# Moving the mean square and the variance, another order of the beginning, and deeper rings of gathered rows and results

## Chip, cores and metric

One core of a Trainium2 chip runs the whole kernel as one program with an instruction stream for each engine: TensorE (PE), VectorE (DVE), ScalarE (ACT), GpSimd (POOL) and SyncE (SP, which here only issues DMAs). The metric is the device time of one execution in microseconds; lower is better.

## What is computed

The input x is 16 sequences of 1024 tokens with 256 features. The output is `x + attn(xn) + ffn(xn)`, where `xn = layernorm(x)`.

- The first branch is a phase memory. `key = xn Wk' + bk`, `query = xn Wq' + bq`, `value = xn Wv' + bv`; the phases are `tanh(key Wkp' + bkp) * phase_scale` and the same of the query. `value*cos(key_phase)` and `value*sin(key_phase)` are summed cumulatively within chunks of 64 tokens; `retrieved = mem_real*cos(query_phase) + mem_imag*sin(query_phase)`, divided by 16, is layer-normalised (gain, bias), multiplied by Wo, and `bo` and xn are added.
- The second branch is a mixture of 8 experts. Router logits `sigmoid(xn Wr')` choose for each sequence and expert the best 128 of the 1024 tokens. Those rows are gathered; q, k, v come from the expert's Wqkv (256 x 384), the first 64 features of q and k are rotated by the token's position, one head of attention (128 wide, causal by token position) follows, its result is scaled by the token's gate and multiplied by the expert's Wo, and is added into the token's output row.

## The kernel before

**Stage 1, phase memory.** A unit is 512 tokens by 128 of the 256 features, so there are 64 units (`UNITS`). The work is written as a software pipeline by hand: `run_steps` calls each engine's `step(k, m, s)` in order. `s` is the step's number while the steps are unrolled (up to 7 and from 48 on) and `None` inside the loop of eight steps between; `u = 8*k + m`. `has(s, lo, hi)` says whether a part runs in that step. In step u an engine does different parts of different units: statistics of x for the pair of 128-token tiles u+7, normalising for u+4, transposing for u+3, splitting the transposed tokens in a high and a low part for u+3 and u+2, the K, Q and V projections of unit u, its tanh, `frac` (the phase in turns, less its whole number) and its sine and cosine, `bound` (V times sine and cosine), the scan and `turned` (memory times the query's cosine) for unit u-1, the output projection and the mean square `m_sq` for unit u-4, and `var` and `final` (the scaled output row tiles) for unit u-5. Semaphores, waited for by counts, link the engines; each engine executes its list strictly in order.

The parts that the change touches, with the lines of the profile:

- ACT step: two tanhs (L516), normalising (L522, two of them), `whole` (L550), `high_tokens` (L534), absolute value (L566), sine (L567), cosine (L569), and then `m_sq` (L574), the square of a column of the projection's PSUM banks `pj` (128 x 2).
- DVE step: `var` (L712, from `pj` and `m_sq`), `bound` (L718), low part of the tokens (L726), `bn_stats` (L733), `final` twice (L688), `bn_aggr` (L744), `frac` (L748), scan (L756), `shift` (L699), `turned` (L764). `final` waits for POOL's `rstd2`, which POOL makes from `var` by two instructions (L935, a power in L939).
- PE step: K and Q (L353), router logits (L360), V (L368), transposes (L377), the output projection of unit u-4 (L387, L389). The projection's tile t waits until `final(t)` of the unit before has read the same bank (`final_done`); `m_sq` waits for the projection.

Steps 64 to 68 have no K, Q or V work: they only finish units. In the same steps DVE begins stage 2: from step 66 on the selection's rounds stand at the start of its step.

**Beginning.** The weights Wkp, Wk, Wqp, Wq, Wv, Wo are loaded by ACT's queue in that order. `turn_weight(n)` transposes one on PE (`wt_mm`), `turned_weight(n)` copies it out on ACT (`wt_done`), `fold(n)` multiplies two weights (L405), `high_part(n)` (ACT) and a subtraction on DVE split the product. PE's list is turn 0, turn 1, fold 0, the small vectors, fold 1, turn 2, first transposes, both bias products, more transposes, turn 3. PE's step 0 waits for `split_done` 6 (all split weights) and `fold_done` 1 ahead of its first K matmul. SP issues two loads of x, then ten small loads, then two more of x.

**Stage 2, selection.** 16 rounds of `max` and `match_replace` on DVE (L660, L662; three rounds in each of the steps 66 to 68, the rest after them), a scan, 16 `max_index` (L824), and the row numbers (L832).

**Stage 3, experts.** 128 expert units in the same manner. POOL issues for each an indirect DMA that gathers its 128 rows of 352 floats (L999) into one of 8 buffers `xg`, and an indirect DMA that adds 128 result rows of 256 floats to the output (L1005) from one of 4 buffers `xp`. POOL's list is unrolled: at n it issues gather n+5, then scatter n-3, which waits for `xp_done`. A gather waits until DVE has rotated the unit that had the buffer (`rope_done`). DVE's write of a result (L905) waits for `scattered`, the landing of the scatter that had its buffer. PE waits for a gather's landing ahead of its transposes (L485). PE, ACT and DVE run a loop of eight units between unrolled ends (`run_expert_steps`).

## Time and profile before

| | us |
|---|---|
| median of 3 runs (lowest, highest) | 1043.75 (1041.84, 1043.80) |
| the profiled execution: its own time | 1043.02 |
| its span in the profile | 1041.3 |

| engine | busy us | share of the span | instructions |
|---|---|---|---|
| PE | 868.1 | 83% | 4670 |
| DVE | 883.7 | 85% | 2334 |
| ACT | 701.9 | 67% | 1595 |
| POOL | 763.2 | 73% | 748 |

Times in the profile are microseconds from the start of the span. In a timeline row the columns are start, duration, engine, line, operation, output and inputs with shapes, count, and in brackets how long the engine had been idle before and what released it. Rows of one engine can overlap by a tenth of a microsecond, as an instruction begins before the one ahead has drained. Stage 1 ends at about 544, the selection at 615, and the rest is stage 3.

### The profile page before, as it was taken

How to read it: one execution, taken by the hardware profiler on the slowest of the kernel's cores; microseconds unless marked ns; L12 is line 12 of the kernel's file. 1: busy time of each engine (PE TensorE's matmuls, PEld its weight loads, DVE VectorE, ACT ScalarE, POOL GpSimd, SP SyncE). 2: the span in 40 equal slices, each digit the busy share in tenths (PEclk: the TensorE clock that was granted, in tenths of full speed). 3: DMA queues.
4: the chain of work that ended last, by engine and by line, in shares of the span. 5: the costliest groups of instructions: out<-in, count | busy, mean ns of one | idle time of the engine just before them, and what ended most of it. 6: DMA issues, size and time to landing. Idle time of an engine off the chain costs nothing. (4 is left out here: it accounts for less than half of the span.)

```text
span 1041.3 us, 17792 instructions
## 1 busy us (share of the span) xinstructions
PE 868.1 (83%) x4670; PEld 700.3 (67%) x4670; DVE 883.7 (85%) x2334; ACT 701.9 (67%) x1595; POOL 763.2 (73%) x748
## 2 busy tenths in 40 slices
PE   6899999999999999999974019888888888888884
PEld 4567777777777777777753019777777777777773
DVE  5699999999999999999988968877777777777774
ACT  4889998999999989999850006555555555555552
POOL 2378888888888888888771025888888888888885
PEclk8999999999999999999976559999999999999998
DMA  9567777877767877865461414555555555555554
GB/s 310 162 178 180 174 158 171 199 199 170 183 147 180 203 170 179 199 121 110 84 143 21 141 42 77 97 99 97 96 97 97 99 96 98 99 97 96 97 97 58
DMA packets 80743, 138.35 MB, mean 133 GB/s; under 512 B 23849, under 2 KB 61250, under 8 KB 80450
## 3 DMA queue, kind: packets, MB, share of 16 engines
q0 software_dynamic: 35840, 73.42, 42.8%
q1 hardware_dynamic: 43234, 62.94, 18.6%
q10 hardware_dynamic: 1632, 1.57, 0.5%
q8 instruction: 14, 0.23, 0.1%
q14 instruction: 23, 0.19, 0.1%
HBM read 69.75 MB, written 91.23 MB: 155 GB/s over the span
## 5 line engine op out<-in xcount | busy, mean ns | idle before, releaser
L1005 POOL DMA_INDIRECT out_x<-trig,row_ids x128 | 203.6, 1591 | 46.3 <-issue 37.8
L353 PE MATMUL kq_banks<-xn_split,w_split 128*128 128x512 f32 x768 | 196.0, 404 | 3.6 <-DVE frac L748 3.6
L999 POOL DMA_INDIRECT trig<-xn_rows,row_ids x128 | 129.1, 1009 | 77.7 <-DVE row_ids L832 38.9
L462 PE MATMUL kq_banks<-xn_split,w_split 128*128 (+1 forms) x768 | 168.2, 354 | 0.2 <-ACT sq_area L609 0.2
L353 PEld LDWEIGHTS kq_banks<-xn_split,w_split 128*128 128x128 f32 x768 | 140.8, 190 | 33.5 <-issue 4.6
L387 PE MATMUL proj_banks<-wo_c,retr 128*128 128x257 f32 x512 | 144.0, 408 | 19.5 <-DVE row_area L688 19.5
L756 DVE TENSOR_TENSOR_SCAN w_nat<-bank,bound 128x1024 f32<-128x1024 bf16 x64 | 146.1, 2283 | 0.4 <-POOL w_nat L945 0.4
L368 PE MATMUL bank<-xn_split,w_split 128*128 128x512 f32 x384 | 106.1, 411 | 29.1 <-DVE bound L718 29.1
L462 PEld LDWEIGHTS kq_banks<-xn_split,w_split 128*128 128x128 f32 x768 | 129.8, 190 | 0.6 <-ACT sq_area L609 0.6
L615 ACT ACTIVATE w_split<-kq_banks 128x256 fp32r<-128x256 f32 x128 | 49.0, 383 | 113.4 <-PE kq_banks L485 113.4
L368 PEld LDWEIGHTS bank<-xn_split,w_split 128*128 128x128 f32 x384 | 67.2, 188 | 73.1 <-DVE bound L718 61.6
L387 PEld LDWEIGHTS proj_banks<-wo_c,retr 128*128 128x128 f32 x512 | 92.0, 200 | 27.8 <-issue 19.7
L485 PE MATMUL kq_banks<-ident,trig 128*128 128x128 f32 x256 | 53.6, 291 | 53.0 <-DMA trig<-xn_rows,row_ids 51.9
L516 ACT ACTIVATE tanhs<-kq_banks,kq_bias 128x512 f32<-128x512 f32 x128 | 86.7, 681 | 11.3 <-PE kq_banks L353 6.7
L485 PEld LDWEIGHTS kq_banks<-ident,trig 128*128 128x128 f32 x256 | 27.1, 142 | 97.4 <-issue 76.4
L609 ACT ACTIVATE sq_area<-kq_banks 128x386 f32<-128x386 f32 x128 | 63.0, 492 | 34.6 <-PE kq_banks L462 34.5
L718 DVE SCALAR_TENSOR_TENSOR bound<-bank,vec,trig 128x1024 f32<-128x1024 f32 x64 | 82.2, 1284 | 4.4 <-ACT trig L569 4.4
L748 DVE SCALAR_TENSOR_TENSOR frac<-tanhs,turns,kq_banks 128x1024 f32<-128x1024 f32 x64 | 80.2, 1253 | 6.4 <-ACT kq_banks L550 6.3
L566 ACT ACTIVATE frac_abs<-frac 128x1024 f32<-128x1024 f32 x64 | 67.6, 1057 | 20.3 <-DVE frac L748 18.2
L905 DVE TENSOR_SCALAR trig<-proj_banks,row_scale 128x256 f32<-128x256 f32 x128 | 62.0, 484 | 18.1 <-PE proj_banks L478 1.0
L478 PE MATMUL proj_banks<-x_sb,tanhs 128*128 (+1 forms) x256 | 76.7, 382 | 0.4 <-ACT tanhs L627 0.4
L883 DVE TENSOR_SCALAR_CACHE_REDUCE scratch_s<-bank 128x128 f32<-128x128 f32 x128 | 37.2, 291 | 45.2 <-PE bank L491 44.8
(130 smaller groups left out, 2188.4 us busy)
## 6 DMA issues: line engine op xcount, KB each, us to landing
out_x<-row_area POOLq DMA_DIRECT2D x64, 512.0 KB, 6.2
x_sb<-in_L_attn_x SPq DMA_DIRECT2D x32, 512.0 KB, 3.6
xn_rows<-row_area SPq DMA_DIRECT2D x32, 512.0 KB, 3.4
xn_rows<-rope_rows SPq DMA_DIRECT2D x16, 384.0 KB, 11.2
row_area<-in_L_ffn_Wqkv SPq DMA_DIRECT2D x8, 384.0 KB, 6.0
trig<-xn_rows,row_ids POOLq DMA_INDIRECT x128, 3.0
out_x<-trig,row_ids POOLq DMA_INDIRECT x128
logit_rows<-lg_sb SPq DMA_DIRECT2D x64, 16.0 KB
```

The source lines that it names most:

```text
L353: mm = pe.matmul(bank[:, :], w_split[:, n, c, wp, f * P:(f + 1) * P], part[:, j, c, :], start=(g + c == 0), stop=(g + c == 3))
L368: mm = pe.matmul(V_BANK, w_split[:, 2, c, wp, f * P:(f + 1) * P], part[:, j, c, :], start=(g + c == 0), stop=(g + c == 3))
L387: pe.matmul(pj[:, t, 0:D + 1], retr[:, mh, c, here], wo_c[:, c, :], start=(c == 0), stop=(c == 1))
L462: mm = pe.matmul(ps[1][:, 0:QW], xg_split[:, m % 2, xpart, c * P:(c + 1) * P], w_cur[:, row + c, wp, :], start=(g + c == 0), stop=(g + c = ...
L478: pe.matmul(ps[6 + (m - 3) % 2][:, 0:D], av_t[:, (m - 3) % 2, :], w_fo[:, (k + (m - 3) // 8) // 2, :], start=True, stop=True).then_inc(xp_ ...
L485: mm = pe.transpose(ps[0][:, c * P:(c + 1) * P], xg[:, g, c * P:(c + 1) * P], ident[:, :])
L516: nc.scalar.activation(tanhs[:, m % 2, n, :], bank[:, :], ACT.Tanh, bias=kq_bias[:, n, f:f + 1]).then_inc(tanh_done, 1)
L718: nc.vector.scalar_tensor_tensor(out=bound[:, :, :], in0=ps[2].unsqueeze(1).to_broadcast([P, 2, HALF]), scalar=vec[:, 4, p:p + 1], in1=tri ...
L748: nc.vector.scalar_tensor_tensor(out=frac[:, m % 2].rearrange("p n t -> p (n t)"), in0=tanhs[:, m % 2].rearrange("p n t -> p (n t)"), scal ...
L756: nc.vector.tensor_tensor_scan(memory[:, :, :].rearrange("p n t -> p (n t)"), restart, bound[:, :, :].rearrange("p n t -> p (n t)"), 0.0, ...
L999: nc.gpsimd.indirect_dma_start(out=xg[:, ahead % 8, :], out_offset=None, in_=xn_rows, in_offset=bass.IndirectOffsetOnAxis(ap=row_ids[:, ah ...
L1005: nc.gpsimd.indirect_dma_start(out=out_rows, out_offset=bass.IndirectOffsetOnAxis(ap=row_ids[:, behind:behind + 1].bitcast(U32), axis=0), ...
```

## The change

1. `m_sq` moves on ACT from behind the cosine to between sine and cosine (in steps without these it stays last). `var` moves on DVE from the start of step u+1, ahead of `bound`, to step u, behind the scan and ahead of `shift` and `turned`.
2. The beginning has another order on PE, ACT, DVE and SP: the second load of x goes behind the ten small loads; PE takes the small vectors ahead of fold 0 and turn 1 behind it, and mixes bias products and transposes in between; step 0's K matmuls wait for two split weights only, and the last transposes of the beginning, turn 3 and the wait for all split weights come behind K and Q of unit 0; DVE's preparation of the scan (`set_restart`) moves to its step 1.
3. `xg` has 16 buffers in place of 8 and `xp` 8 in place of 4. `xg` lies in one new area `wide` that also holds `trig`, `frac_abs` and `bound`, `xp` in `retr`. POOL issues gather n+10 at n. The loops of stage 3 have bodies of sixteen units (`run_expert_rounds`) with the counts of the semaphores adapted.

```diff
-        frac_abs = sb("frac_abs", [P, 2, HALF])
-        trig = sb("trig", [P, 2, 2, 2, HALF])
-        bound = sb("bound", [P, 2, HALF])
+        wide = sb("wide", [P, 12 * HALF])
+        trig = wide[:, 0:8 * HALF].rearrange("p (s c n t) -> p s c n t", s=2, c=2, n=2)
+        frac_abs = wide[:, 8 * HALF:10 * HALF].rearrange("p (n t) -> p n t", n=2)
+        bound = wide[:, 10 * HALF:12 * HALF].rearrange("p (n t) -> p n t", n=2)
...
-        xg = trig_flat[:, 0:8 * GROW].rearrange("p (s w) -> p s w", s=8)
-        xp = trig_flat[:, 8 * GROW:8 * GROW + 4 * D].rearrange("p (s w) -> p s w", s=4)
+        xg = wide[:, 0:16 * GROW].rearrange("p (s w) -> p s w", s=16)
+        xp = retr[:, :, :, :].rearrange("p h c t -> p (h c t)").rearrange("p (s w) -> p s w", s=8)
...
+        def run_expert_rounds(eng, step):
+
+            for i in range(-5, 16):
+                step(i // 16, i % 16, i)
...
-            for h in range(2):
-                load_x(h, h)
+            load_x(0, 0)
             for n, v in enumerate((bk, bq, bkp, bqp, bv, phase_scale, ln_g, ln_b)):
                 sp.dma_start(vec_rows[2 * n:2 * n + 2, :], v.rearrange("(a p) -> a p", p=P)).then_inc(vec_in, 16)
             sp.dma_start(bo_row[:, :], bo.rearrange("(a n) -> a n", a=1)).then_inc(bo_in, 16)
             sp.dma_start(wr_nat[:, :], Wr).then_inc(wr_in, 16)
-            for h in range(2, 4):
+            for h in range(1, 4):
...
-                    pe.wait_ge(fold_done, 1)
-                    pe.wait_ge(split_done, 6)
+                    pe.wait_ge(split_done, 2)
...
+                    if s == 0:
+                        transposes(-1, 7, -1)
+                        turn_weight(3)
+                        pe.wait_ge(split_done, 6)
+                        pe.wait_ge(fold_done, 1)
...
             turn_weight(0)
-            turn_weight(1)
-            fold(0)
             pe.wait_ge(vec_in, 16 * 8)
             pe.transpose(ps[4][:, 0:16], vec_rows[:, :], ident[0:16, 0:16]).then_inc(vec_mm, 1)
             pe.wait_ge(wr_in, 16)
             for c in range(2):
                 mm = pe.transpose(ps[5][:, c * E:(c + 1) * E], wr_nat[:, c * P:(c + 1) * P], ident[0:E, 0:E])
             mm.then_inc(vec_mm, 1)
+            fold(0)
+            turn_weight(1)
+            pe.wait_ge(vec_done, 2)
+            fold_bias(0)
+            transposes(-1, 5, -3)
             fold(1)
+            fold_bias(1)
+            transposes(-1, 6, -2)
+            pe.wait_ge(fold_done, 1)
             turn_weight(2)
-            pe.wait_ge(vec_done, 2)
-            step(-1, 5, -3)
-            pe.wait_ge(wt_done, 3)
-            for n in range(2):
-                for c in range(2):
-                    for a in range(2):
-                        mm = pe.matmul(ps[2][:, 2 * n + c:2 * n + c + 1], w_tr[:, n, a, c * P:(c + 1) * P],
-                                       vec[:, n, a:a + 1], start=(a == 0), stop=(a == 1))
-            mm.then_inc(fold_mm, 1)
-            step(-1, 6, -2)
-            turn_weight(3)
-            run_steps(pe, step, -1)
+            run_steps(pe, step, 0)
...
+                if s == 0:
+                    high_tokens(-1, 7, -1)
+                    turned_weight(3)
+                if s is None or s >= 0:
+                    high_tokens(k, m, s)
...
+                def mean_square():
+
+                    if has(s, 4, UNITS + 4):
+                        wait(act, var_done, u - 5)
+                        wait(act, proj_mm, 2 * u - 6)
+                        nc.scalar.activation(m_sq[:, (m - 4) % 2, :], pj[:, :, D], ACT.Square, scale=1.0 / D
+                                             ).then_inc(msq_done, 1)
+
                 if has(s, 0, UNITS):
                     p = m % 2
                     wait(act, frac_done, u + 1)
...
                     wait(act, sine_part_done, u - 1)
                     nc.scalar.activation(frac_abs[:, :, :], frac[:, p], ACT.Abs).then_inc(abs_done, 1)
                     nc.scalar.activation(trig[:, p, 1], frac[:, p], ACT.Sin, scale=TWO_PI).then_inc(trig_done, 1)
+                    mean_square()
...
-                if has(s, 4, UNITS + 4):
-                    wait(act, var_done, u - 5)
-                    wait(act, proj_mm, 2 * u - 6)
-                    nc.scalar.activation(m_sq[:, (m - 4) % 2, :], pj[:, :, D], ACT.Square, scale=1.0 / D
-                                         ).then_inc(msq_done, 1)
+                else:
+                    mean_square()
...
             turned_weight(0)
-            turned_weight(1)
-            high_part(0)
             step(-1, 4, -4)
+            high_part(0)
+            turned_weight(1)
+            step(-1, 5, -3)
+            high_tokens(-1, 5, -3)
             high_part(1)
+            high_tokens(-1, 6, -2)
             turned_weight(2)
-            step(-1, 5, -3)
             run_steps(act, step, -2)
...
-                if has_final:
-                    wait(dve, ve2_done, u - 6)
-                    wait(dve, msq_done, u - 4)
-                    nc.vector.scalar_tensor_tensor(out=var2[:, (m - 5) % 2, :], in0=pj[:, :, D + 1], scalar=1.0 / D,
-                                                   in1=m_sq[:, (m - 5) % 2, :], op0=ALU.mult, op1=ALU.subtract
-                                                   ).then_inc(var_done, 1)
+                if s == 1:
+                    set_restart()
...
+                if has(s, 4, UNITS + 4):
+                    wait(dve, ve2_done, u - 5)
+                    wait(dve, msq_done, u - 3)
+                    nc.vector.scalar_tensor_tensor(out=var2[:, m % 2, :], in0=pj[:, :, D + 1], scalar=1.0 / D,
+                                                   in1=m_sq[:, m % 2, :], op0=ALU.mult, op1=ALU.subtract
+                                                   ).then_inc(var_done, 1)
+                if s is None or s >= -2:
                     shift_rows()
                 if had_unit:
...
+            low_part(0)
             dve.wait_ge(vec_done, 2)
+            nc.vector.tensor_scalar(turns[:, :], vec[:, 5, :], 1.0 / TWO_PI, None, ALU.mult).then_inc(turns_set, 1)
+            low_tokens(-1, 6, -2)
+            low_part(1)
+            dve.wait_ge(bias_mm, 2)
+            nc.vector.tensor_tensor(kq_bias[:, :, :], ps[2][:, 0:4].rearrange("p (n c) -> p n c", n=2),
+                                    vec[:, 2:4, :], ALU.add).then_inc(fold_done, 1)
+            low_tokens(-1, 7, -1)
...
+            for early in range(-3, 0):
+                step(-1, early + 8, early)
+
+            def set_restart():
...
-                    wait(dve, scattered[u], 16 * (2 * k + (m - 3) // 4))
+                    wait(dve, scattered[(m - 3) % 8], 16 * (2 * k + (m - 3) // 8))
...
-            for n in range(-5, EXPERT_UNITS + 3):
-                ahead, behind = n + 5, n - 3
+            for n in range(-10, EXPERT_UNITS + 3):
+                ahead, behind = n + 10, n - 3
                 if ahead < EXPERT_UNITS:
-                    wait(pool, rope_done, ahead - 7)
+                    wait(pool, rope_done, ahead - 15)
                     nc.gpsimd.indirect_dma_start(
-                        out=xg[:, ahead % 8, :], out_offset=None, in_=xn_rows,
+                        out=xg[:, ahead % 16, :], out_offset=None, in_=xn_rows,
                         in_offset=bass.IndirectOffsetOnAxis(ap=row_ids[:, ahead:ahead + 1].bitcast(U32), axis=0)
-                    ).then_inc(gathered[ahead % 8], 16)
+                    ).then_inc(gathered[ahead % 16], 16)
```

## Rows read from the trace of the kernel before

**Rows 1.** Windows: us, busy PE, PEld, DVE, ACT, POOL, clock, DMA share, GB/s.
```profile
300.00:400.00 100.00, 94.29 (x455) 73.55 (x454) 96.12 (x158) 90.14 (x131) 83.70 (x95) 1.00 0.76 175
540.00:560.00 20.00, 10.15 (x29) 8.20 (x28) 16.88 (x24) 2.86 (x5) 8.83 (x11) 0.52 0.41 84
700.00:800.00 100.00, 87.32 (x561) 74.10 (x562) 78.33 (x348) 55.47 (x220) 80.80 (x64) 1.00 0.58 97
```

**Rows 2.** Chain of waits that ended last, shares of the span by line.
```profile
by line: POOL out_x L1005 18.2%; POOL trig L999 11.2%; issue 7.1%; DVE found L824 1.7%; DMA trig<-xn_rows,row_ids 1.0%; PE kq_banks L462 0.9%; DVE x_sb L662 0.9%; DVE top L660 0.8%; PE kq_banks L485 0.2%; PE bank L490 0.2%; DVE frac L820 0.
```

**Rows 3.** Timeline, one step of stage 1 on DVE and ACT.
```profile
309.39 1.25 DVE L748 SCALAR_TENSOR_TENSOR frac<-tanhs,turns,kq_banks 128x1024 f32<-128x1024 f32 x1
...
310.56 2.28 DVE L756 TENSOR_TENSOR_SCAN w_nat<-bank,bound 128x1024 f32<-128x1024 bf16 x1
...
311.64 1.04 ACT L567 ACTIVATE trig<-frac 128x1024 f32<-128x1024 f32 x1
...
312.59 1.14 ACT L569 ACTIVATE trig<-frac_abs,halfpi 128x1024 f32<-128x1024 f32 x1
...
312.95 0.69 DVE L764 TENSOR_TENSOR w_nat<-w_nat,trig 128x512 f32<-128x512 f32 x1
...
313.63 0.15 ACT L574 ACTIVATE m_sq<-proj_banks 128x2 f32<-128x2 f32 x1
...
313.68 1.46 ACT L516 ACTIVATE tanhs<-kq_banks,kq_bias 128x512 f32<-128x512 f32 x2
...
313.89 0.16 DVE L712 SCALAR_TENSOR_TENSOR var<-proj_banks,m_sq 128x2 f32<-128x2 f32 x1 [0.25 <-ACT m_sq L574]
...
314.03 1.28 DVE L718 SCALAR_TENSOR_TENSOR bound<-bank,vec,trig 128x1024 f32<-128x1024 f32 x1
```

**Rows 4.** Source L712: what its engine idled for, us and times.
```profile
  ACT m_sq L574: 15.0, 59
```

**Rows 5.** Timeline, the first small operations and first units.
```profile
8.98 3.62 PE L405 MATMUL kq_banks<-w_tr,w_nat 128*128 128x256 f32 x8
...
13.25 1.10 ACT L522 ACTIVATE row_area<-x_sb,shift,rstd 128x256 f32<-128x256 f32 x2
...
17.42 0.15 DVE L699 SCALAR_TENSOR_TENSOR shift<-mv,rstd 128x4 f32<-128x4 f32 x1
...
23.30 4.57 PE L353 MATMUL kq_banks<-xn_split,w_split 128*128 128x512 f32 x12
...
30.12 1.28 DVE L748 SCALAR_TENSOR_TENSOR frac<-tanhs,turns,kq_banks 128x1024 f32<-128x1024 f32 x1 [3.96 <-ACT kq_banks L550]
```

**Rows 6.** Timeline, steps 64 to 67, where the last units are finished.
```profile
541.48 0.17 ACT L574 ACTIVATE m_sq<-proj_banks 128x2 f32<-128x2 f32 x1 [6.78 <-PE proj_banks L389]
...
543.31 0.88 DVE L688 SCALAR_TENSOR_TENSOR row_area<-proj_banks,rstd,const_row 128x256 f32<-128x256 f32 x2 [1.40 <-POOL rstd L939]
...
554.31 0.88 DVE L688 SCALAR_TENSOR_TENSOR row_area<-proj_banks,rstd,const_row 128x256 f32<-128x256 f32 x2 [1.37 <-POOL rstd L939]
...
554.94 2.05 PE L387 MATMUL proj_banks<-wo_c,retr 128*128 128x257 f32 x4 [6.59 <-DVE row_area L688]
...
559.40 0.17 ACT L574 ACTIVATE m_sq<-proj_banks 128x2 f32<-128x2 f32 x1 [10.78 <-PE proj_banks L389]
```

**Rows 7.** Waits of 540 to 620: us in total, times, longest.
```profile
DVE row_area L688 <- POOL rstd L939: 5.5, 4, 1.4
```

**Rows 8.** Groups by line of 650 to 1000 on POOL: busy, mean; idle.
```profile
L1005 POOL DMA_INDIRECT out_x<-trig,row_ids x109 | 173.5, 1592 | 33.2 <-issue 33.2
L999 POOL DMA_INDIRECT trig<-xn_rows,row_ids x109 | 110.4, 1013 | 33.2 <-issue 32.9 <-DVE sq_area L876 0.3
```

**Rows 9.** Timeline, POOL where stage 3 begins.
```profile
625.99 0.95 POOL L999 DMA_INDIRECT trig<-xn_rows,row_ids  x1 [0.30 <-issue]
...
634.05 1.75 POOL L1005 DMA_INDIRECT out_x<-trig,row_ids  x1 [7.11 <-DVE trig L905]
```

**Rows 10.** Source L1005: what POOL idled for, us and times.
```profile
  DVE trig L905: 8.6, 4
```

153 lines of the change are left out of this document (79 added, 74 removed).

## The prediction

> **What bounds the kernel now.** I read the busy time in windows first, then the chain of waits, then the timeline of one place in each stage. The windows [rows 1] show three regimes. In stage 1 DVE is busy 96 of 100 us and no other engine is above 95. In the selection DVE is again the busiest (16.9 of 20), PE stands at a granted clock of 0.52, its lower level. In stage 3 no unit engine is full, but POOL has 80.8 of 100 and what is missing there is a fixed 0.30 us ahead of each indirect DMA [rows 8]: 173.5 + 110.4 busy and 66.4 of "issue" make 350.3 of the 350 us looked at, so POOL never waits for data there. The chain of waits [rows 2] says the same: the two indirect DMAs and the issue time carry it. 109 units in 350 us are 3.21 us each, which is one scatter (1.59), one gather (1.01) and twice 0.30. So a deeper ring can't make stage 3's steady part faster; only POOL's idle time can be won, and the source view says that it is 8.6 us in all [rows 10], 7.11 of it ahead of the first scatter [rows 9].
>
> In stage 1 the step is a ring of waits between two engines [rows 3]: `frac` 309.39, absolute value, sine 311.64, cosine 312.59 to 313.73, `m_sq` 313.63 to 313.78, `var` 313.89, `bound` 314.03, then low part, statistics, `final` and `frac` again. DVE stands idle 0.25 ahead of `var` for `m_sq`, in 59 steps, 15.0 us in total [rows 4].
>
> **m_sq and var in the steps 5 to 63.** What `bound` needs is the cosine. An ACT result reaches DVE 0.11 after its end (313.78 to 313.89). With `var` out of the way `bound` could start at 313.73 + 0.11 = 313.84 in place of 314.03, 0.19 earlier, less what `m_sq` costs now that it stands ahead of the cosine. That cost the trace doesn't show in this place. In the old place the next instruction, a tanh, starts 0.05 after `m_sq` starts (313.63, 313.68), since one ACT instruction begins 0.10 before the one ahead ends (cosine's end 313.73, `m_sq`'s start 313.63): 0.15 - 0.10 = 0.05. The other bound is no overlap on either side, 0.15 + 0.10 = 0.25. I take 0.06, close to the row. The gain is 0.13 a step, 59 steps: 7.7 us. The ends are 0.19 x 59 = 11.2 won (cost nothing) and 0.06 x 59 = 3.5 lost.
>
> DVE's own order allows it: `m_sq` at 312.59 to 312.74 releases `var` at 312.85, the scan's end is 312.84, `turned` (now 312.95) moves to about 313.1 and ends at 313.8, so `bound` is ready for its cosine at 313.84 with next to nothing to spare; another 0.1 of delay there would cost 0.1. `var` itself goes from one gap to another and costs nothing while this cover holds. POOL gets `var` a microsecond earlier, which it doesn't need. Behind `m_sq` on ACT only the cosine is queued; the projection that it waits for is over by then.
>
> The Trainium skill, ScalarE: Activation LUTs, section What ACT_TABLE_LOAD costs, says that an activation with immediate scale and bias takes 186 ns plus 0.833 ns an element and that neighbours overlap by some 93 ns. By that `m_sq` would cost 0.095 of ACT, an estimate from the page. The row shows 0.15 for it and 0.10 of overlap, so I keep the row.
>
> **m_sq and var in the steps 64 to 67.** Here the move bites. The old order puts the rounds of the selection between `final` of one unit and `var` of the next. While DVE does rounds, PE multiplies the next projection, which must wait for that `final`, and ACT squares: `final` starts 554.31, the first matmul 554.94, `m_sq` 559.40 to 559.57 [rows 6], all hidden. At PE's lower clock four of the matmuls take 2.05. The old price is DVE's wait for POOL's `rstd2`, 1.40 and 1.37 in the rows, 5.5 in four [rows 7]. In the new order `var` stands directly behind `final` in these steps, as there is no scan: DVE waits from the end of `final` (554.31 + 0.88 = 555.19) until 559.57 + 0.11 = 559.68, 4.5 us, with nothing to do; the rounds queue behind it, and everything to the end of the program queues behind the rounds. In return the wait for `rstd2` is covered by the rounds. 4.49 - 1.38 = 3.11 net, three times (units 61, 62, 63): 9.3. For unit 60 in step 64 `var` waits until 541.48 + 0.17 + 0.11 = 541.76 ahead of `turned` and the gate's first operation, which used to fill that time, and the 1.40 goes; I put this at 0.3 lost, an estimate. Together +9.6 us. From both sides: if PE found its full clock, the projection would be about half as long and the sum near +4; if the wait for `rstd2` stayed, it would be +13.8 + 0.3, 14.
>
> **The beginning.** The first K matmuls start at 23.30 and take 4.57 for twelve; the first `frac` is at 30.12 [rows 5]. The first activations of tokens (L522) stand at 13.25 because ACT waits for fold 0 (8.98, 3.62 us) ahead of them. In the new order K waits for two split weights, and its chain is: small vectors, fold 0, turn 1, bias, transposes, fold 1, bias, transposes, high part, low part. With the second load of x behind the ten small ones the latter land early; fold 0 starts perhaps 1.5 us earlier than 8.98, and I come to K at about 18.5, nearly 5 us earlier. But `frac` 0 does not follow K. It now waits on DVE and ACT: `shift` of the second half tile stands behind the split of V (about 19.8, against 17.42), behind it four normalisations at 0.55 (half of 1.10), two tanhs (0.73 each), a normalisation, `whole`, a normalisation, the high part of the last transposes, and DVE's low part and statistics, which stand ahead of `frac` in step 0. I sum this to 28.3, 1.8 us earlier. The later second x load is needed for statistics at about 10, where DVE has slack. `set_restart`, now in step 1, lies in DVE's wait for sine and cosine. The bounds are nearly all of K's lead, -4.8, and +1.5 if the small loads land late and push the whole chain.
>
> **Rings.** POOL issues 14 gathers ahead of its first scatter in place of 9. The five at 0.95 + 0.30 take 6.25 of the 7.11 us that it waits there [rows 9], and are missing from the later sum. The compute side then runs up to seven units ahead and reaches the end early, so the 1.5 us of the last three waits (8.6 - 7.1) [rows 10] go too. `xp` with eight buffers lets results run ahead as far. The loop bodies of sixteen cost nothing as long as the other engines have the slack of the windows. Together -7.75; the ends are 0 and -8.6.
>
> **The sum.** 1043.02 (own time of the profiled execution; it is 0.7 below the median 1043.75) - 1.8 - 7.7 + 9.6 - 7.75 = 1035.4 us. Around the span nothing changes (1.7 us).
>
> **Rivals.**
> - Slower: `m_sq` ahead of the cosine costs 0.25, since neither neighbour overlaps it. For: a read of PSUM between two of SBUF is nowhere in the trace. Against: the tanh 0.05 behind it. Without the steps 5 to 63 the sum is +0.05, so the kernel is slower as soon as `m_sq` costs more than 0.19; at 0.25 it is 1043.02 - 1.8 + 3.5 + 9.6 - 7.75 = 1046.6.
> - Stage 1 does not move: `turned`, now later, or a wait on PE or POOL holds `bound` where it was. For: 0.04 of room. Against: none of them waits last today. 1043.1.
> - The wait in 64 to 67 does not appear, because something I didn't see covers it: 1035.4 - 9.6 = 1025.8. Against it stands the order of the instructions itself.
> - The rings bring nothing, since gathers in a burst or scatters in a burst take longer: 1043.2. The first nine gathers run at 0.95 each, which is against it.
> - `m_sq` costs some 0.1: 59 x 0.09 = 5.3, 1037.8. This is what the page's figures would make of it.
>
> **How the numbers follow.** My forecast has 0.56, with its own range 1032 to 1039 from the beginning's bounds. The last rival has 0.14, the slower one 0.08, stage 1 unmoved 0.09, no wait at the end of stage 1 0.08, the rings 0.05. Less than 0.2% (2 us) can't be told from no change. So faster is 0.56 + 0.14 + 0.08, rounded to 0.79 for edges, same 0.13, slower 0.08. To leave out no more than 2 in 10 the range takes in the cases at 1043: 1031 to 1043.5.
>
> **What would show it.** In stage 1's timeline `bound` starts 0.11 behind the cosine, the step shrinks from 8.02 to about 7.9, and DVE's idle time stands ahead of `bound`. Between 541 and 577 `var` (new line) shows three idle times of about 4.5 released by `m_sq`, and `final` none; the selection ends 9.6 later, counted from the last `bound`. First K at 18.5, first `frac` at 28.3. Fourteen gathers ahead of the first scatter, about 0.9 idle there, and none for results at the end. I am wrong if the step is not shorter, if the three waits are absent, or if POOL waits for results inside stage 3.

## The result, and the profile after

The changed kernel takes 1037.2 us (median of 6 runs, 1034.41 to 1039.71) against 1043.78 before in the same session (6 runs, 1041.59 to 1044.96): ratio 0.9942, interval 0.9922 to 0.9961. The forecast was 1035.4, the range 1031 to 1043.5. The six runs lie in two groups, three at 1034.4 to 1035.5 and three at 1038.9 to 1039.7, so the median is a value that no run took; how near the forecast comes to it is in part luck. The profiled execution of the changed kernel took 1038.96 with a span of 1037.3. Measured at four marks, its difference of 4.0 in span from the profile before is

| stretch | before | after | difference | predicted |
|---|---|---|---|---|
| start to the second `frac` | 37.45 | 40.15 | +2.70 | -1.8 |
| second `frac` to the last `bound` | 497.46 | 488.42 | -9.04 | -7.7 |
| last `bound` to the first gather | 80.87 | 90.60 | +9.73 | +9.6 |
| first gather to the end | 425.5 | 418.1 | -7.4 | -7.75 |

Three terms came out close and one, the beginning, had the wrong sign. The windows of the kernel after (columns as in [rows 1]):

```profile
300.00:400.00 100.00, 96.37 (x460) 74.57 (x459) 98.36 (x160) 93.05 (x135) 90.70 (x98) 1.00 0.75 177
540.00:560.00 20.00, 6.82 (x21) 5.57 (x19) 12.36 (x18) 0.34 (x2) 5.39 (x7) 0.50 0.17 26
700.00:800.00 100.00, 92.44 (x607) 81.36 (x606) 82.22 (x379) 60.68 (x241) 80.80 (x64) 1.00 0.57 97
```

Against [rows 1] DVE went from 96.1 to 98.4 busy in stage 1 and from 16.9 to 12.4 of 20 in the selection: there the gain was made, here it was given back. In stage 3 POOL has the same 80.80 (x64): in this window the steady part did not move, as predicted, though PE and ACT do more in it, because they run ahead.

**Stage 1.** One step of the kernel after, timeline of ACT and DVE (start, us, engine, line):

```profile
307.75 2.28 DVE L784 TENSOR_TENSOR_SCAN w_nat<-bank,wide 128x1024 f32<-128x1024 bf16 x1
...
309.79 0.15 ACT L585 ACTIVATE m_sq<-proj_banks 128x2 f32<-128x2 f32 x1
309.84 1.14 ACT L597 ACTIVATE wide<-wide,halfpi 128x1024 f32<-128x1024 f32 x1
...
310.04 0.16 DVE L790 SCALAR_TENSOR_TENSOR var<-proj_banks,m_sq 128x2 f32<-128x2 f32 x1
...
310.36 0.69 DVE L798 TENSOR_TENSOR w_nat<-w_nat,wide 128x512 f32<-128x512 f32 x1
311.01 1.28 DVE L750 SCALAR_TENSOR_TENSOR wide<-bank,vec,wide 128x1024 f32<-128x1024 f32 x1
```

The tile `wide` in the last row is `bound`'s. `m_sq` moves the cosine's start by 0.05. The cosine ends at 310.98 and `bound` starts 0.03 later; before it was 0.30 [rows 3: 313.73 and 314.03]. In every other step DVE even stands idle 0.17 ahead of `bound`, released by the cosine, and `bound` still starts 0.03 behind the cosine's end: the cosine is what releases it. Most steps are 7.81 us in place of 8.02 (over a loop body of eight, 7.83 on average in place of 8.01), and DVE's wait of 15.0 us for `m_sq` [rows 4] is gone from the loop.

**Steps 64 to 67**, timeline of the kernel after, `final` of unit 61 and then projection, `m_sq` and `var` of unit 62:

```profile
551.38 0.88 DVE L724 SCALAR_TENSOR_TENSOR row_area<-proj_banks,rstd,const_row 128x256 f32<-128x256 f32 x2
...
552.01 2.05 PE L404 MATMUL proj_banks<-wo_c,retr 128*128 128x257 f32 x4 [9.60 <-DVE row_area L724]
...
556.51 0.17 ACT L585 ACTIVATE m_sq<-proj_banks 128x2 f32<-128x2 f32 x1 [13.83 <-PE proj_banks L406]
556.79 0.16 DVE L790 SCALAR_TENSOR_TENSOR var<-proj_banks,m_sq 128x2 f32<-128x2 f32 x1 [4.54 <-ACT m_sq L585]
```

`final` no longer has the 1.40 ahead of it [rows 6], and `var` has 4.54, three times, and 2.28 once. DVE's waits for `m_sq` between 530 and 580 sum to 15.9 us, where before 5.5 were waits for `rstd` [rows 7]: +10.4. DVE's other waits in that window go from 1.3 to 0.3, so 9.4 of the stretch's 9.73 are waits of DVE.

**Stage 3.** The timeline's row of the first scatter:

```profile
638.17 1.75 POOL L1046 DMA_INDIRECT out_x<-retr,row_ids  x1 [1.54 <-DVE retr L946]
```

The groups of POOL in 650 to 1000 (busy us, mean ns, idle before):

```profile
L1046 POOL DMA_INDIRECT out_x<-retr,row_ids x110 | 175.7, 1597 | 33.5 <-issue 32.3 <-DVE retr L946 1.2
L1040 POOL DMA_INDIRECT wide<-xn_rows,row_ids x110 | 108.5, 987 | 33.6 <-issue 32.3 <-DVE sq_area L917 1.2
```

And what POOL idled for ahead of all its 128 scatters (us, times), from the view of the line:

```profile
  issue: 37.2, 122
  DVE retr L946: 3.1, 6
```

Fourteen gathers stand ahead of the first scatter and 1.54 us of idle time are left of 7.11 [rows 9]; 3.1 are left of 8.6 [rows 10]. A pair costs nearly what it cost before, 3.19 us in place of 3.21, but not quite: the mean of a gather fell from 1013 to 987 ns [rows 8]. Over all 128 gathers it is 126.1 us in place of 129.1. The waits behind the 7.11 in the kernel before, which the prediction puts at 1.5 us, are 0.30 and these two:

```profile
1026.19 1.55 POOL L1005 DMA_INDIRECT out_x<-trig,row_ids  x1 [0.55 <-DVE trig L905]
1028.35 1.56 POOL L1005 DMA_INDIRECT out_x<-trig,row_ids  x1 [0.60 <-DVE trig L905]
```

Each of the three holds the 0.30 that stands ahead of every indirect DMA, so only 0.55 of them could be won.

**The beginning**, timeline of PE, DVE and ACT:

```profile
8.25 0.28 PE L446 MATMUL bank<-ident,vec_rows 16*128 16x16 f32 x1 [1.31 <-DMA vec_rows<-in_L_attn_ln_b]
...
8.86 3.78 PE L422 MATMUL kq_banks<-w_tr,w_nat 128*128 128x256 f32 x8
12.44 1.06 PE L413 MATMUL kq_banks<-ident,w_nat 128*128 128x128 f32 x4
...
15.74 2.95 PE L422 MATMUL kq_banks<-w_tr,w_nat 128*128 128x256 f32 x8
...
21.52 3.02 PE L373 MATMUL kq_banks<-xn_split,w_split 128*128 128x512 f32 x12 [0.69 <-DVE wr_split L828]
...
31.04 1.25 DVE L776 SCALAR_TENSOR_TENSOR frac<-tanhs,turns,kq_banks 128x1024 f32<-128x1024 f32 x1
...
32.44 5.46 PE L373 MATMUL kq_banks<-xn_split,w_split 128*128 128x512 f32 x12 [1.59 <-DVE frac L776]
...
37.94 0.69 ACT L545 ACTIVATE tanhs<-kq_banks,kq_bias 128x512 f32<-128x512 f32 x1 [1.87 <-PE kq_banks L373]
...
40.15 1.28 DVE L776 SCALAR_TENSOR_TENSOR frac<-tanhs,turns,kq_banks 128x1024 f32<-128x1024 f32 x1 [1.71 <-ACT kq_banks L566]
```

Two rows of the kernel before, a tanh of the first unit and the second twelve K matmuls:

```profile
26.31 0.69 ACT L516 ACTIVATE tanhs<-kq_banks,kq_bias 128x512 f32<-128x512 f32 x1 [1.99 <-PE kq_banks L353]
...
31.55 3.03 PE L353 MATMUL kq_banks<-xn_split,w_split 128*128 128x512 f32 x12 [1.40 <-DVE frac L748]
```

K starts 1.8 us earlier than before [rows 5], but the first `frac` 0.9 later, and the second twelve K matmuls take 5.46 in place of 3.03. ACT's second tanh of that unit waits 1.87 for them and `frac` waits 1.71 for ACT, so the second `frac` stands 9.11 behind the first, where it was 7.32. That is 1.8 of the 2.7 lost; the other 0.9 were lost before the first `frac`.

PE works from 8.25 to 20 without a wait, and up to the second fold its instructions take about twice the time they take afterwards: four transposes 1.06, later 0.60; the first fold 3.78, where one at the short durations takes 1.89 (in the run with only the new beginning, below). The second fold, 2.95, lies across the change. The profile prints a granted clock of 1.00 for that stretch, so here the durations had to be read.

### The profile page after: what moved, and what is told of

Its sections match the earlier page's. It is cut to its first block, busy times and chain, and to the rows that moved or that the text cites. A ratio compares the mean times of both kernels' runs of the same rounds, so it can differ in the third digit from the quotient of the medians.

```text
span 1037.3 us, 17612 instructions
## 1 busy us (share of the span) xinstructions
PE 865.8 (83%) x4670; PEld 706.0 (68%) x4670; DVE 874.9 (84%) x2334; ACT 701.9 (68%) x1595; POOL 783.9 (76%) x748
## 4 chain that ended last, share of the span: by engine, by line
POOL 22%; PE 14%; DVE 8%; issue 6%; ACT 2%; DMA 1%; DVEq 0%; ACTq 0%; POOLq 0%
POOL out_x L1046 14%; POOL wide L1040 8%; PE kq_banks L481 4%; PE proj_banks L404 2%; DVE x_sb L689 2%; DVE top L687 2%; DVE found L865 2%; PE proj_banks L497 1%; PE bank L509 1%; PE bank L514 1%; PE kq_banks L373 1%; PE kq_banks L504 1%; PE bank L487 1%; DMA wide<-xn_rows,row_ids 1%; PE bank L393 1%
## 5 line engine op out<-in xcount | busy, mean ns | idle before, releaser
L1046 POOL DMA_INDIRECT out_x<-retr,row_ids x128 | 204.1, 1594 | 40.2 <-issue 37.2
L1040 POOL DMA_INDIRECT wide<-xn_rows,row_ids x128 | 126.1, 985 | 77.7 <-DVE row_ids L873 38.9
L784 DVE TENSOR_TENSOR_SCAN w_nat<-bank,wide 128x1024 f32<-128x1024 bf16 x64 | 146.1, 2282 | 0.0
L946 DVE TENSOR_SCALAR retr<-proj_banks,row_scale 128x256 f32<-128x256 f32 x128 | 61.9, 484 | 43.4 <-DMA out_x<-retr,row_ids 34.9
L750 DVE SCALAR_TENSOR_TENSOR wide<-bank,vec,wide 128x1024 f32<-128x1024 f32 x64 | 82.1, 1283 | 9.9 <-ACT wide L597 9.4
L504 PE MATMUL kq_banks<-ident,wide 128*128 128x128 f32 x256 | 52.3, 287 | 39.7 <-DMA wide<-xn_rows,row_ids 38.6
L593 ACT ACTIVATE wide<-frac 128x1024 f32<-128x1024 f32 x64 | 67.6, 1057 | 21.2 <-DVE frac L776 18.8
L504 PEld LDWEIGHTS kq_banks<-ident,wide 128*128 128x128 f32 x256 | 29.5, 142 | 75.2 <-issue 63.5
L551 ACT ACTIVATE row_area<-x_sb,shift,rstd 128x256 f32<-128x256 f32 x128 | 75.1, 590 | 2.1 <-DVE shift L735 2.0
```

The lines of the kernel that those rows point to most:

```text
L504: mm = pe.transpose(ps[0][:, c * P:(c + 1) * P], xg[:, g, c * P:(c + 1) * P], ident[:, :])
L750: nc.vector.scalar_tensor_tensor(out=bound[:, :, :], in0=ps[2].unsqueeze(1).to_broadcast([P, 2, HALF]), scalar=vec[:, 4, p:p + 1], in1=tri ...
L784: nc.vector.tensor_tensor_scan(memory[:, :, :].rearrange("p n t -> p (n t)"), restart, bound[:, :, :].rearrange("p n t -> p (n t)"), 0.0, ...
L1040: nc.gpsimd.indirect_dma_start(out=xg[:, ahead % 16, :], out_offset=None, in_=xn_rows, in_offset=bass.IndirectOffsetOnAxis(ap=row_ids[:, a ...
L1046: nc.gpsimd.indirect_dma_start(out=out_rows, out_offset=bass.IndirectOffsetOnAxis(ap=row_ids[:, behind:behind + 1].bitcast(U32), axis=0), ...
```

## The experiments

Ratios are to the kernel before, run on the same chip in the same session (medians 1043.9, 1042.75, 1043.97 and 1042.96 in the four sessions).

**One part at a time.** The kernel before with only m_sq and var moved:

```diff
+                    mean_square()
...
-                if has_final:
-                    wait(dve, ve2_done, u - 6)
...
+                if has(s, 4, UNITS + 4):
+                    wait(dve, ve2_done, u - 5)
...
```

> The kernel before with only m_sq and var moved. Theory A, by stages: the step of stage 1 falls from 8.02 to 7.81 us (as in the changed kernel), some 9 us won up to the last bound, and the steps 64 to 68 lose 9.7 again by three waits of 4.5 for m_sq: 1043.8 - 9.0 + 9.7, so 1044.5, same within 2. Rival B, that the longer selection of the changed kernel comes from something else (its new buffers or its clock): no waits of 4.5, 1035.

Measured: 1045.69 us (9 runs), ratio 1.0021 (1.0010 to 1.0032). The step is 7.81, last `bound` to first gather 90.8. By the prediction's two terms, -7.7 + 9.6, it would be +1.9; it is +1.8. That they agree so closely is luck: in the profile the loop wins 8.7 (497.46 to 488.76) and the steps behind it lose 9.9 (80.87 to 90.8), +1.2 together, and the rest lies in stretches that this edit does not touch. So this part of the change, alone, makes the kernel slower, by 1 to 2 us: it wins in the loop and gives more back in four steps behind it.

The kernel before with only the rings (sixteen buffers of rows, eight of results, loop bodies of sixteen):

```diff
-            for n in range(-5, EXPERT_UNITS + 3):
+            for n in range(-10, EXPERT_UNITS + 3):
```

> The kernel before with only the rings of 16 and 8 buffers, the 14 gathers ahead and the loop bodies of sixteen. Theory A: only the idle time of POOL is won, 5 x 1.25 at the start of stage 3 and 1.5 at its end, and POOL's 3.2 us per unit stays: 1036.2. Rival B, that a deeper ring changes the pace itself (fewer short gathers of 1.1 us): more than 9 us, below 1035. Rival C, that it takes the other two parts to win anything: 1043.8.

Measured: 1035.22 us, ratio 0.9926 (0.9909 to 0.9942), 8.7 us; the profiles differ by 7.95. The first scatter stands behind 0.81 of idle time, where I had predicted 0.9. Rival B holds in part: the 128 gathers take 125.8 us in place of 129.1, so 3.3 of the gain are shorter gathers and not idle time.

The kernel before with only the new beginning:

```diff
+            fold_bias(0)
+            transposes(-1, 5, -3)
             fold(1)
+            fold_bias(1)
+            transposes(-1, 6, -2)
```

> The kernel before with only the new order of the beginning. Theory A: the changed kernel's profile has frac of unit 1 at 40.15 in place of 37.45, so this alone is slower by 2.7 us in runs whose second K matmuls run at PE's lower clock, and about 1 us faster in the others; the times fall in two groups 3 to 4 us apart, median 1044 to 1046. Rival B: the order as such costs nothing and wins about 2, 1042, in one group.

Measured: 1047.02 us (5 runs, 1043.43 to 1047.72), ratio 1.0027 (1.0009 to 1.0046). The runs lie in two groups, at 1043.7 and at 1047.3. The profiled one is of the lower group:

```profile
9.22 3.63 PE L412 MATMUL kq_banks<-w_tr,w_nat 128*128 128x256 f32 x8
12.69 0.60 PE L403 MATMUL kq_banks<-ident,w_nat 128*128 128x128 f32 x4
...
14.40 1.89 PE L412 MATMUL kq_banks<-w_tr,w_nat 128*128 128x256 f32 x8
...
19.12 4.58 PE L363 MATMUL kq_banks<-xn_split,w_split 128*128 128x512 f32 x12 [0.68 <-DVE wr_split L812]
```

Here the short durations set in at 12.7, K starts at 19.12 and `frac` at 28.65, where the prediction had 18.5 and 28.3. The second `frac` is at 36.70, 0.75 earlier than before, and yet the span is 1.0 longer; 2.0 of that lie in stage 3, which this edit does not touch (its 128 scatters take 205.7 us in place of 203.6). In the changed kernel's profile the short durations set in only within the second fold. That is the difference between the groups: 2.4 us at K and 3.4 at the second `frac` (36.70 and 40.15). The changed kernel's six runs are the same two groups, 1034.41 to 1035.5 and 1038.91 to 1039.71. All ten profiles with the new beginning, here and below, fit this: the three of an upper group have K at 21.5 to 22.1 and the second `frac` at 40.2 to 40.8, the seven others K at 17.3 to 19.9 and the second `frac` at 34.9 to 37.8.

**Steps 64 to 67.** The changed kernel with var at its old place in these steps alone:

```diff
+                if s is not None and s > UNITS:
+                    wait(dve, ve2_done, u - 6)
...
-                if has(s, 4, UNITS + 4):
+                if has(s, 4, UNITS):
```

> The changed kernel, but in the steps 64 to 68 var stands again where it was, behind the rounds and ahead of final; up to step 63 it stays behind the scan. Theory A: the three waits of 4.5 go and the four waits of 1.4 for rstd2 come back, 9.7 us less than the changed kernel: 1037.2 - 9.7 = 1027.5. Rival B: the units then end no earlier because DVE meets another wait (PE at its lower clock, the gate's exponential): above 1033.

Measured: 1026.19 us (4 runs, 1025.46 to 1029.62), ratio 0.9834 (0.9818 to 0.9851), 11.0 below the changed kernel at the medians. Group against group it is 9.4: 1025.83 against 1035.23 in the quicker runs, 1029.62 against 1038.96 in the slower ones; the profiled one is of the slower. Last `bound` to first gather is 80.65 as before, and DVE's waits of 530 to 580 are the old ones again:

```profile
DVE row_area L724 <- POOL rstd L986: 5.5, 4, 1.4
DVE var L748 <- ACT m_sq L585: 0.4, 1, 0.4
```

The waits differ by 15.9 - 5.9 = 10.0 and the stretch by 9.95, one for one: nothing else was hidden under them.

**What m_sq costs between sine and cosine.** The changed kernel with a second, unused m_sq at that place:

```diff
+                            nc.scalar.activation(m_sq_again[:, (m - 4) % 2, :], pj[:, :, D], ACT.Square, scale=1.0 / D)
```

> The changed kernel with m_sq computed a second time, into a tile of its own that nothing reads, between the sine and the cosine. It measures the price of one small activation at that place, the term on which the slower rival of the prediction stood. Theory (the gap of 0.05 us from m_sq to the cosine's start in the trace after is all it costs, because the cosine's own 0.9 us covers the rest): the step goes from 7.81 to about 7.86, 64 steps add 3.2, the time is about 1040.4. Rival (an extra activation takes 0.25 us of the engine whatever stands around it): step 8.06 and about 1053. Second rival (ScalarE has slack in the step since the change, so nothing moves): 1037.2. A value between the first two would mean that what the page of the profile prints as the start of m_sq hides part of its price.

```profile
312.26 0.15 ACT L588 ACTIVATE m_sq_again<-proj_banks 128x2 f32<-128x2 f32 x1
312.31 0.16 ACT L590 ACTIVATE m_sq<-proj_banks 128x2 f32<-128x2 f32 x1
312.36 1.15 ACT L602 ACTIVATE wide<-wide,halfpi 128x1024 f32<-128x1024 f32 x1
```

Measured: 1038.47 us, ratio 0.9958 (0.9941 to 0.9974); in the profile the step is 7.865 in place of 7.81, and from the second `frac` to the last `bound` it takes 491.98 in place of 488.42, 3.56 us over the 60 steps that have it, 0.06 a step. The medians are only 1.3 apart, since the changed kernel's lies between its groups: the four quicker runs here (1037.45 to 1039.21) are 2.7 above the quicker ones there, the slower one (1043.23) is 4.3 above. The rows are 0.05 apart. The slower rival's 0.25 is excluded, and ACT has no slack that would swallow even this.

**Which of the two moves earned the step.** The changed kernel with var back at its old place in every step, m_sq between sine and cosine:

```diff
+                if has_final:
+                    wait(dve, ve2_done, u - 6)
...
-                if has(s, 4, UNITS + 4):
-                    wait(dve, ve2_done, u - 5)
...
```

> The changed kernel with m_sq between sine and cosine as changed, but DVE's var back at its old place in every step, just ahead of the bound. It tells which of the two moves earned the 0.21 us per step. Theory (ScalarE's order is the one that counts: the bound waits for the last activation, and var's work of 0.14 fits ahead of the bound as soon as it no longer waits for m_sq): step 7.81 to 7.87, the end without the three waits of 4.54, so 1026 to 1030. Rival (half of the gain is DVE's: var ahead of the bound still ends later than the cosine): step 7.95 to 8.0, some 10 us more than the kernel with var at its old place only in the steps behind the loop, so about 1036. Either way the steps 64 to 67 take 80.7 from the last bound to the first gather.

```profile
315.37 1.15 ACT L597 ACTIVATE wide<-wide,halfpi 128x1024 f32<-128x1024 f32 x1
...
315.68 0.69 DVE L798 TENSOR_TENSOR turned<-w_nat,wide 128x512 f32<-128x512 f32 x1
316.29 0.15 DVE L748 SCALAR_TENSOR_TENSOR var<-proj_banks,m_sq 128x2 f32<-128x2 f32 x1
316.55 1.28 DVE L756 SCALAR_TENSOR_TENSOR wide<-bank,vec,wide 128x1024 f32<-128x1024 f32 x1
```

Measured: 1026.47 us, ratio 0.9843 (0.9826 to 0.9859). The step is 7.81 as well, and `bound` again 0.03 behind the cosine (315.37 + 1.15 = 316.52), although `var` stands directly ahead of it. From the second `frac` to the last `bound` it is 488.25, as in the changed kernel, and from there to the first gather 80.96 in place of 90.60. So ACT's move earned all of the gain in the loop, and DVE's earned nothing there and cost 9.6 us behind it. I had seen the two as one edit; this kernel needs only the first.

**A better place for var at the end.** The changed kernel with the var of the last units between the second and third round of the selection:

```diff
+                        if r % 3 == 2 and has_final:
+                            variance()
                         top_round(r)
```

> The changed kernel, with the var of the last units between the second and the third selection round of the steps 66 to 68, where m_sq is done long before and GpSimd's rstd2 can run beside the selection's third round. The kernel with var at its old place there measured 1026.2 and has, as the kernel before, waits of DVE for rstd2 of 1.38 us each in those steps. Theory: the three waits go too, 4 x 1.4 = 5 us at most less the cut of the selection into two stretches, so about 1022. Rival (the final waits for rstd2 was filled by something that is late next: m_sq or PE): no gain over 1026.2. Last bound to first gather: 76 by the theory, 80.7 by the rival.

```profile
557.43 0.16 DVE L713 SCALAR_TENSOR_TENSOR var<-proj_banks,m_sq 128x2 f32<-128x2 f32 x1
...
560.08 0.88 DVE L735 SCALAR_TENSOR_TENSOR row_area<-proj_banks,rstd,const_row 128x256 f32<-128x256 f32 x2
```

Measured: 1021.15 us (4 runs), ratio 0.9804 (0.9777 to 0.9832). In the steps 66 to 68 neither `var` nor `final` waits; last `bound` to first gather is 76.24. Of the old 5.5 only the first 1.40 is left.

The same with the beginning of the kernel before:

```diff
             fold(1)
-            fold_bias(1)
-            transposes(-1, 6, -2)
...
+            step(-1, 5, -3)
...
+            step(-1, 6, -2)
```

> The kernel of the last run with the beginning of the kernel before; rings, m_sq and var as in the last run. It tells what the new order of the beginning costs when all else is as changed. Theory (the new order loses 2.8 us at the median, as its run alone did, and as frac of the second step 40.15 against 37.45 shows): about 3 us below the last run, near 1019 to 1020, with its runs in one group. Rival (the loss of the new beginning alone is swallowed or made by the ring of rows or by m_sq): same as the last run.

Measured: 1021.83 us (1021.23 to 1022.3), ratio 0.9798 (0.9781 to 0.9814). My theory, 3 us less, failed: the two beginnings are equal at the median. But the old one gives one value, and the new one three runs from 1019.62 to 1021.92 and one at 1025.65. The new order is some 1.5 us better if PE is quick and some 4 worse if it is not.

**Why PE is slow in the beginning.** The changed kernel with 16 unused transposes of the identity, 12 ahead of Wkp's and 4 behind:

```diff
+            for j in range(12):
+                pe.transpose(ps[6][:, 0:P], ident[:, :], ident[:, :])
             turn_weight(0)
```

> The changed kernel with 16 more transposes of ident on PE, into a bank that nothing reads then: 12 between 1.8 us, when ident is there, and the landing of Wkp at 5.1 to 5.9, and 4 behind the transposes of Wkp, which end at 6.9, ahead of vec_rows at 8.1. They compute nothing that is used. Theory on the failed step (in the trace after, PE's instructions take the long durations, fold 3.78 and 2.95 and four transposes 1.06 to 1.09, from 8.9 to 17, and the order of the beginning puts them on the chain; the runs fall into two groups 4 us apart by when the short ones set in, at 12.7 or at 17): a PE that has worked since 1.8 has the short durations early, fold(0) takes 1.9 and not 3.78, K starts at 17.3 to 19.3 instead of 21.52, frac of step 0 comes at 27 to 28.7 instead of 31.04, and the time is 1033 to 1035 with all runs in one group. Rival (what sets the long durations is the fold's form or the DMA traffic beside it, 400 to 480 GB/s in that stretch): nothing moves, 1037.2 in two groups. Second rival (the work spent early brings the granted clock down earlier, as before has 0.50 from 20 to 24): K starts early but takes 4.6, and the second K is no earlier: 1036 to 1038.

```profile
2.04 2.82 PE L445 MATMUL proj_banks<-ident 128*128 128x128 f32 x12 [2.04 <-POOL causal L963]
...
9.00 0.38 PE L453 MATMUL bank<-ident,wr_nat 8*128 8x8 f32 x2 [0.65 <-DMA wr_nat<-in_L_ffn_Wr]
9.30 3.78 PE L422 MATMUL kq_banks<-w_tr,w_nat 128*128 128x256 f32 x8
```

Measured: 1035.93 us (1034.02 to 1039.26), ratio 0.9933 (0.9911 to 0.9955). The first fold takes 3.78 as ever, and the runs still spread over 5 us. The theory in this form failed. The same on top of the better place for var:

> The kernel with the var of the last units between the second and third selection round (1021.15), with the same 16 transposes in the beginning. If the theory of the beginning holds, its runs are all at or below the lower group of that kernel (1019.6 to 1021.9), about 1018 to 1020; by the rival that the clock only falls earlier it is 1021 to 1022.

Measured: 1021.93 us (1019.96 to 1025.42), ratio 0.9806 (0.9786 to 0.9825): no gain either. But PE still stood idle three times for about 0.6 us, so I filled these gaps with 23 transposes in place of 16, 3 of them between vec_rows and wr_nat. More work and fewer gaps came in one edit:

```diff
             pe.transpose(ps[4][:, 0:16], vec_rows[:, :], ident[0:16, 0:16]).then_inc(vec_mm, 1)
+            for j in range(3):
+                pe.transpose(ps[6][:, 0:P], ident[:, :], ident[:, :])
```

> The kernel with the var of the last units in the selection (1021.15 us; its runs 1019.62, 1020.37, 1021.92 and 1025.65), with 23 more transposes of ident that compute nothing that is used: 14 ahead of Wkp's transposes, 6 behind them and 3 behind the transpose of vec_rows, so that PE has work without a gap from 2.0 us to fold(0) at 9.3. With 16 of them PE still stood idle for 0.63, 0.71 and 0.56 ahead of Wkp, vec_rows and wr_nat, and fold(0) still took 3.53 to 3.78, the runs still 5.4 apart. Theory: it is those gaps that kept the durations long; without them fold(0) takes 1.9, the short durations are there before 9.3 in every run, K starts at 17.5, and all runs lie at 1018 to 1020. Rival: work ahead of fold(0) does not decide when the short durations set in; fold(0) takes 3.4 to 3.8 again, the short ones set in at 12.7, 14.4 or 17, and the runs lie from 1020 to 1025.5 as before.

```profile
2.04 3.25 PE L445 MATMUL proj_banks<-ident 128*128 128x128 f32 x14 [2.04 <-POOL causal L978]
5.09 1.11 PE L413 MATMUL kq_banks<-ident,w_nat 128*128 128x128 f32 x4
5.99 1.49 PE L448 MATMUL proj_banks<-ident 128*128 128x128 f32 x6
8.21 0.23 PE L450 MATMUL bank<-ident,vec_rows 16*128 16x16 f32 x1 [0.73 <-DMA vec_rows<-in_L_attn_ln_b]
8.37 0.55 PE L452 MATMUL proj_banks<-ident 128*128 128x128 f32 x3
...
9.07 1.99 PE L422 MATMUL kq_banks<-w_tr,w_nat 128*128 128x256 f32 x8
...
17.34 4.58 PE L373 MATMUL kq_banks<-xn_split,w_split 128*128 128x512 f32 x12 [0.69 <-DVE wr_split L847]
```

Measured: 1019.96 us (1017.95 to 1020.12, 5 runs), ratio 0.9775 (0.9761 to 0.9788), the fastest kernel of this study at the median, though the interval overlaps that of the kernel without the transposes (0.9777 to 0.9832). The fold takes 1.99, where the thirteen other profiles have 3.41 to 3.78, K starts at 17.34 and the first `frac` comes at 26.87. So PE's rate, and not the form of the fold or the DMA beside it (514 GB/s from 8 to 12, within the 400 to 588 of the kernels with the slow fold), was the cause of the late K. That it also makes the two groups fits the ten profiles; that the transposes remove the slower group is not shown, as five runs without a slow one also come by chance (about two in three runs of the other kernels with this beginning are quick, and one of those kernels has four quick runs of four). One gap of 0.73 was left, but it did not decide: the transpose of vec_rows behind it already takes 0.23 in place of 0.28 and the three behind that 0.55, so the short durations were there by then. What this execution has ahead of it, and the one with 16 transposes has not, is PE at work from 2.04 to 7.5 without a pause. Whether the missing gap of 0.63 ahead of Wkp or the added work did it, these runs do not separate.

**What the ring of results earns.** The changed kernel with four buffers of results:

```diff
-                    nc.vector.tensor_scalar(xp[:, (m - 3) % 8, :], ps[6 + u % 2][:, 0:D], row_scale[:, u % 2:u % 2 + 1], None,
+                    nc.vector.tensor_scalar(xp[:, u, :], ps[6 + u % 2][:, 0:D], row_scale[:, u % 2:u % 2 + 1], None,
```

> The changed kernel with the ring of results at four buffers as before, the ring of gathered rows at sixteen. It splits what the rings earned (8.6 us alone) into its two terms. Theory (the prediction's split: the ten gathers ahead of the first scatter earn 5 times 1.25, the eight results the 1.5 that GpSimd lost to waits for results): 1037.2 + 1.5 = 1038.7, GpSimd's waits in the steady part about 1.5 more. Rival (with 16 rows ahead the scatters come closer together, and with four buffers DVE's xp waits for a landing of 3.8 us so that the results come late each time): 1042 or more. Other rival (four suffice): 1037.2.

```profile
DVE retr L946 <- DMA out_x<-retr,row_ids: 83.9, 102, 1.0
```

Measured: 1037.13 us (7 runs), ratio 0.9949 (0.9933 to 0.9966): at the median it can't be told from the changed kernel. One pair of profiles can tell more, since that of the 16 transposes on the changed kernel has the same first gather (616.38 and 616.39): its last scatter starts at 1022.65, the one with four buffers at 1024.35, behind three waits for results of 0.3 to 0.7 above the usual 0.30. DVE waits 83.9 us for landed scatters between 650 and 1000 in place of 33.9, and none of it shows there, as POOL is the bound. So the sixteen buffers of rows earn nearly all, and the eight results about 1.5 to 1.7, at the very end: 1.5 are the three waits, the rest is within what the same stretch differs by between profiles.

## Why the prediction was right, and where it was not

- **The steps of the loop.** Right in mechanism, the term 0.13 mis-sized. m_sq costs 0.05 to 0.06 (0.06 taken). The Trainium skill, ScalarE: Activation LUTs, section What ACT_TABLE_LOAD costs, led to an estimate of 0.095; the rows do not agree, they show 0.05, and the run with a second one 0.055 to 0.06. What I had too large was the step from ACT to DVE: I took the 0.11 that stood behind the small `m_sq`, and behind the 1024 wide cosine it is 0.03 in the loop and 0.10 in the steps written out. The gain is 0.21 in most steps of the loop, 0.18 on average (one step in eight is 7.95, and two before were not 8.02 either), and less in the written ones, so 9.0 in all.
- **var there.** I had DVE's move as a condition of the gain ("with `var` out of the way"). It was not: `var` fits into DVE's wait for the cosine once it no longer waits for `m_sq` itself.
- **Steps 64 to 67.** Right: three waits of 4.54 (4.5 predicted), no 1.40 ahead of `final`, +9.73 for +9.6. For unit 60 the idle time ahead of `var` is 2.28 less the 1.40 that went, 0.9, where 0.3 was taken; it is small, and DVE's other waits there, 1.0 less, were not in the sum either. The other bound has a slip: 3 x 4.49 is 13.5 and not 13.8.
- **Rings.** The number is right, -7.4 for -7.75, and so is the first wait, 5.6 won of 6.25 (1.54 idle for 0.9); that the sum fits is in part luck. The term of 1.5 for the last three waits was mis-sized: 0.55 could be won, and was. Two terms were missing, of opposite sign. The 128 gathers take 3.0 us less, which "a deeper ring can't make stage 3's steady part faster" excluded: 128.6 to 129.1 us in the three profiles with eight buffers of rows, 125.8 to 126.5 in the eleven with sixteen. Why they are shorter is open. And fourteen scatters now stand behind the last gather in place of nine, 1.86 apart, and the program ends 10.6 after the start of the last one, against 9.3 before: 1.3 lost. The scatters took 0.5 more.
- **The beginning.** Wrong: -1.8 predicted, +2.7 in the profile. Two steps failed. The first is "fold 0 starts perhaps 1.5 us earlier", with the durations taken for the chain behind it. Fold 0 started at 8.86, since vec_rows landed only at 8.25, and PE's long durations lasted into the second fold, so K came at 21.52 in place of 18.5. The step from K to the first `frac` was right: 9.5, where 9.8 was predicted, whether the twelve K matmuls took 3.02 or 4.58. Before, the same long durations stand in fold 0 [rows 5] and count for less, because PE stands idle between the folds and K three times for ACT or DVE, 0.30, 1.29 and 1.66. The new order puts folds, biases and transposes of PE into one chain, so each of them counts. The second is a term that the sum does not have: it carries the 1.8 of the first `frac` over to all that follows, but the lower clock now falls on the second K matmuls, 5.46 in place of 3.03, and costs 1.8 between the first and the second `frac`. In all ten profiles with the new order they take 4.35 to 5.46, in the four with the old order 3.03 or 3.04. Where PE is quick from the start, the first `frac` is at 26.87, 3.25 earlier than before, and the second at 34.90, 2.55 earlier: more than I had predicted.
- **The rivals.** The slower one stood on 0.25 for m_sq; it is 0.05. The one without the waits (1025.8) did not happen, but the kernel that takes them away measured 1026.19. Stage 1 moved, and so did the rings.
- **The sum.** The errors partly cancelled: 4.5 too hopeful in the beginning, 1.3 too careful in the loop, and within the rings 3.0 of shorter gathers against 1.3 lost at the end and two terms 1.6 too large together. The parts run alone (+1.8, -8.7, +3.1) add up to -3.8 and not to the -6.6 of all; which of two values 4 us apart a run with the new beginning takes is chance. Group against group most of the difference goes: +1.8 - 8.7 - 0.2 = -7.1 against -8.6 in the quicker runs, and +1.8 - 8.7 + 3.1 = -3.8 against -4.8 in the slower ones. The 1.0 to 1.5 that are left are not explained.

## What to carry to other kernels

An edit that moves an operation to where its input is early in the loop must be checked in the steps written out behind the loop, where the work that gave it its cover is gone; leave those steps in the old order, or put the operation into other work. When two operations are moved together, ask which one the releaser of the next needs; here one move was all the gain and the other all the loss. Where an engine can run a part of the program at either of two rates, as PE did here in its first microseconds, time several executions before you judge an order: one profile shows only one of the groups. Before an order puts PE on the path of a beginning, try whether unused work from its first microsecond makes it quick; here one form of it did and one did not.

## What the runs showed of the hardware

- PE's rate at the start is not to be read from the granted clock, which is 1.00 in all windows up to 16 us. By the durations PE runs at half its later rate (four transposes in 1.06, then in 0.60), so at the lower of its two levels. The traces' own clock records bear this out: their first record is the start of a stretch at 1.00, at 17.87 us in the changed kernel, at 12.56 with only the new beginning, at 13.98 with the 16 transposes and at 7.36 with the 23, each where the durations change, and the view prints 1.00 also where there is no record. So the change came between 12.3 and 18.7 in kernels with the same instructions on PE. 16 transposes with three gaps of about 0.6 us ahead of fold 0 did not change that; 23, with PE at work from 2.04 to 7.5 without a pause, did. The Trainium skill, TensorE: Matmul & The Clock Gate, section Part 1: The HAM clock gate (the "warmup" mystery), says that the array's clock is gated by how busy it has been. By that rule, the trace agrees: the fold took 1.99 behind the 23 transposes and 3.41 to 3.78 in all other profiles. Which gap or how much work decides is not settled by these runs.
- The granted clock falls to 0.5 again in every kernel after that, from 20 to 27 before and from 32 to 38 after; in four kernels with the new beginning it falls twice, over the first K and over the second. Twelve K matmuls cost 3.0 at the upper and up to 5.5 across the lower one. On the second K this costs 0.7 to 1.8 us between the first two `frac`. On the first K it costs nothing in the new order: `frac` stands 9.5 behind K's start with 3.02 and with 4.58. In the order before it may cost something there too: `frac` waits 3.96 for ACT [rows 5], but ACT's first tanh itself waits 1.99 for these matmuls. No run has the old order with the first K at the upper clock.
- From the end of an ACT instruction to a waiting DVE instruction it is 0.03 us behind a wide one in the loop and 0.10 in steps written out, in the changed kernel and in the two of m_sq twice and of var at its old place. What makes the difference is open.
